# Setting the causal mask on the exponentials with VectorE, in place of adding it to the scores with TensorE

### Which function is being tuned?

```python
def attn(x, W_qkv, W_out):
    B, S, D = x.shape
    qkv = jnp.einsum('bsd,ndh->bnsh', x, W_qkv)
    q, k, v = jnp.split(qkv, 3, axis=-1)
    attn = jnp.einsum('bnqh,bnkh->bnqk', q, k) / sqrt(64)
    mask = -1e10 * (1.0 - jnp.tril(jnp.ones((S, S))))
    attn = jax.nn.softmax(attn + mask, axis=-1)
    out = jnp.einsum('bnqk,bnkh->bnqh', attn, v)
    out = out.reshape(B, -1, S)
    return jnp.einsum('bds,nhd->bsd', out, W_out)

def ffn(x, w1, b1, w2, b2):
    return jax.nn.relu(x @ w1 + b1) @ w2 + b2

x = x + attn(layernorm(x), W_qkv, W_out)
x = x + ffn(layernorm(x), w1, b1, w2, b2)
```

### What was edited?

The four matmuls per diagonal step that add -1e10 to the masked scores are gone. Exp is taken of unmasked scores, and VectorE then takes, in place, the minimum of the first 128 columns of p (both heads, 128x256 bf16) and a triangle that holds zero where p must vanish and the greatest bf16 number elsewhere. The first half-product with V of a diagonal step waits for VectorE (`dve_p`) and no longer for ScalarE. VectorE does the mask of step n ahead of its other work of that step. All three order tables are different. The mask tensor has 162 columns in place of 290.

```diff
 ORDER = """
-    ppfff - fffab ff
-    pppppppp ff ffff ab ff pp pppp pppppppp
-    ppfff ff fffa bfff ffp pfpppp pppp ppff pppp pp
-    pppp ppffff
-    ffff aff bfff ffpp fpppp pppp ppfpf pfff pppp fff
-    ffpp pff pff pf f ppppppp
+    ppff ff fabf ffpp
+    ppppppf ff ff abf ff pp pppp ppfpp
+    fpppfp ppfff ff fffa bfff ffpp pppp ppppfp pppf pp
+    pp ppppfppff
+    fff fff afbf fff pppppp ppp fffp fffp ffp ffff
+    fff fpp pppp ppp p pppppppp
 """.split()
...
+DIAG = [si for si in range(NST) if STEPS[si][1] >= 4 * STEPS[si][0]]
...
             def score(n):
...
-                if qlo == 128 * j:
-                    if n == 0:
-                        e.wait_ge(mask_in, 16)
-                    for i in range(2):
-                        for h in range(2):
-                            mm = e.matmul(
-                                AP(arena, (bank + h) * 512 + off + 64 * i, [[AR, 128], [1, 64]]),
-                                maskd[h * 64:(h + 1) * 64, 128 * i:128 * i + 128],
-                                identb[h * 64:(h + 1) * 64, h * 64:(h + 1) * 64],
-                                start=False, stop=True, skip_group_check=True)
                 mm.then_inc(pe_s)
...
-                        if h == 0 and i == off // 128 and k == 0:
+                        if h == 0 and i == off // 128 and k == 0 and j >= 4 * qb:
+                            at(mm, dve_p, DIAG.index(n % NST) + 16 * pair + 1)
+                        elif h == 0 and i == off // 128 and k == 0:
                             at(mm, act_p, n + 1)
...
+            def mask(n):
+
+                ps = AP(p_sb, (n % NP) * 1024, [[NP * 1024, 128], [512, 2], [1, 128]])
+                at(e.tensor_tensor(
+                    ps, ps, AP(maskd, 0, [[162, 128], [0, 2], [1, 128]]), op=ALU.min
+                ), act_p, n + 1).then_inc(dve_p)
...
             for n in range(NSTEP + 1):
+                if n < NSTEP and n % NST in DIAG:
+                    mask(n)
                 for what, i in ITEMS[n]:
...
-    maskd = np.triu(np.full((128, 128), NEG, dtype=np.float32), 1).reshape(2, 64, 128)
-    maskd = np.concatenate([np.concatenate([maskd[0], maskd[1]], axis=1)] * 2, axis=0)
+    maskd = np.triu(np.full((128, 128), 3.3895313892515355e38, dtype=np.float32))
```

More of the change, by code:

```diff
@@ L25 @@
 EPS = 1e-5
-NEG = -1e10
 STEPS = [(qb, j) for qb in range(4) for j in range(4 * qb + 4)]
@@ L48 @@
 ORDER = """
-    ppfff - fffab ff
-    pppppppp ff ffff ab ff pp pppp pppppppp
-    ppfff ff fffa bfff ffp pfpppp pppp ppff pppp pp
-    pppp ppffff
-    ffff aff bfff ffpp fpppp pppp ppfpf pfff pppp fff
-    ffpp pff pff pf f ppppppp
+    ppff ff fabf ffpp
[4 more added lines that the diff above has]
+    fff fpp pppp ppp p pppppppp
 """.split()
 ORDER_6 = """
[L57 to L62, removed]
+    ppfffff fff ab f
+    pppppp ppffff - ab f pp ppp fpfpppp
+    pppppp f - afbf ff ppfp pffpp pppfp ppp pp
+    p ppfpppf
+    ppp ffff a b fppp ppp vpvv pppp pppv v
+    vvp ppvpp pppp - pp ppppp
 """.split()
 ORDER_7 = """
[L65 to L70, removed]
+    ppvvvvvvvvab - fff ppfppppfppfff
+    fff ffa bfff pp pppp pv vvv vpv
+    vvpp pppppp ffff ffff afb fff ppfpfffp pp pppp ppp
+    pp pp
+    ppppppp v - vvavb - vpp pppp ppppp pvppv pp
+    vpp pppp - p p pppppp
 """.split()
@@ L125, in build_program @@
     identf_d = nc.dram_tensor("identf", [128, 128], F32, kind="ExternalInput")
-    maskd_d = nc.dram_tensor("maskd", [128, 290], F32, kind="ExternalInput")
+    maskd_d = nc.dram_tensor("maskd", [128, 162], F32, kind="ExternalInput")
     y_d = nc.dram_tensor("y", [S, D], F32, kind="ExternalOutput")
@@ L142, in build_program @@
         identb = sb("identb_sb", [128, 128], BF16)
-        maskd = sb("maskd_sb", [128, 290], BF16)
+        maskd = sb("maskd_sb", [128, 162], BF16)
         b1c_sb = sb("b1c_sb", [128, NWW], F32)
@@ L238, in build_program @@
         dve_k, dve_o, dve_t = sem("dve_k"), sem("dve_o"), sem("dve_t")
-        dve_v = sem("dve_v")
+        dve_v, dve_p = sem("dve_v"), sem("dve_p")
         dve_h1, dve_y = sem("dve_h1"), sem("dve_y")
@@ L569, in o_tokens @@
                             obf_sb[r:r + 64, ep % 2, 4 * h + i, :],
-                            maskd[r:r + 64, 256:288],
+                            maskd[r:r + 64, 128:160],
                             start=(turn == 0 and i == 0), stop=True, skip_group_check=True)
@@ L861, in vector @@
                 wbq_sb[:, :, :], AP(wtmp_sb, 0, [[256, 128], [1, 256], [0, 2]]),
-                AP(maskd, 288, [[290, 128], [0, 256], [1, 2]]))
+                AP(maskd, 160, [[162, 128], [0, 256], [1, 2]]))
             for n in range(NSTEP + 1):
+                if n < NSTEP and n % NST in DIAG:
+                    mask(n)
                 for what, i in ITEMS[n]:
```

### What does the profiler show before the change?

The page is one execution under the profiler, slowest core; times in us unless marked ns, Lnnn a source line. Parts: engine busy times, 40 slices in busy tenths (PEclk is TensorE's granted clock), DMA queues, the critical chain, the costliest instruction groups (busy, mean ns, idle before and its releaser), DMA issues.

```text
span 859.2 us, 22045 instructions; the slowest of 8 cores (848.6 to 859.2 us)
## 1 busy us (share of the span) xinstructions
PE 804.0 (94%) x9808; PEld 419.8 (49%) x9808; DVE 306.2 (36%) x493; ACT 325.6 (38%) x420; POOL 155.2 (18%) x245
## 2 busy tenths in 40 slices
PE   2999989989899998996999999999999999999998
PEld 1445455655456564664444444444444444444443
DVE  4750234333334433543653006530046410244200
ACT  3563578978799898894010000100000100000000
POOL 0133000445455553003140000400002200000000
PEclk9999999999999999996999999999999999999999
DMA  8999921577666665017734112441114320144010
GB/s 272 294 147 126 118 56 28 47 93 70 91 78 75 80 77 103 4 52 245 249 145 147 37 49 90 146 143 64 37 72 149 143 78 37 37 148 146 13 49 37
DMA packets 32990, 87.53 MB, mean 102 GB/s; under 512 B 6272, under 2 KB 15616, under 8 KB 27904
## 3 DMA queue, kind: packets, MB, share of 16 engines
q0 software_dynamic: 20224, 24.24, 23.2%
q1 hardware_dynamic: 12672, 61.89, 20.6%
HBM read 101.42 MB, written 25.17 MB: 147 GB/s over the span
## 4 chain that ended last, share of the span: by engine, by line
PE 86%; DMA 4%; issue 3%; ACT 2%; DVE 2%; DVEq 1%; SPq 0%; ACTq 0%
PE arena L670 26%; PE arena L646 24%; PE arena L455 10%; PE arena L548 9%; PE arena L512 7%; PE arena L411 4%; DMA x_sb<-x 2%; DMA wstage<-w1b 2%; ACT p_sb L751 2%; PE arena L432 1%; PE arena L567 1%; PE arenab L389 1%; DVE obf_sb L815 1%; PE arena L524 1%; PE arena L488 1%
## 5 line engine op out<-in xcount | busy, mean ns | idle before, releaser
L751 ACT ACTIVATE p_sb<-arena 128x1024 bf16<-128x1024 f32 (+1 forms) x320 | 261.7, 920 | 33.9 <-PE arena L512 18.0
L646 PE MATMUL arena<-lnf_sb,wstage 128*128 128x512 bf16 x1024 | 225.9, 381 | 4.0 <-DMA wstage<-w1b 2.6
L646 PEld LDWEIGHTS arena<-lnf_sb,wstage 128*128 128x128 bf16 x1024 | 99.9, 98 | 123.9 <-issue 7.6
L455 PE MATMUL arena<-lnf_sb,wstage 64*128 64x512 bf16 x896 | 132.5, 381 | 3.3 <-issue 3.3
L894 DVE TENSOR_SCALAR h_sb<-arena,b1c_sb 128x512 bf16<-128x512 f32 x128 | 95.6, 747 | 109.2 <-PE arena L646 108.4
L548 PE MATMUL arena<-v_all,p_sb 64*128 64x65 bf16 x4352 | 113.1, 191 | 9.4 <-issue 5.3
L512 PE MATMUL arena<-qpair,kpair 64*128 64x512 bf16 (+3 forms) x640 | 113.8, 351 | 4.6 <-ACT p_sb L751 3.8
L670 PE MATMUL arena<-lnf_sb,h_sb 128*128 128x512 bf16 x512 | 115.7, 379 | 0.0
L670 PE MATMUL arena<-w2hi_sb,h_sb 128*128 128x512 bf16 x512 | 115.7, 379 | 0.0
L548 PEld LDWEIGHTS arena<-v_all,p_sb 64*128 64x128 bf16 x4352 | 88.7, 95 | 39.3 <-PE arena L548 14.6
L908 DVE TENSOR_TENSOR x_sb<-arena,x_sb 128x512 f32<-128x512 f32 x32 | 22.1, 692 | 198.6 <-PE arena L670 198.6
(11 more groups left out here) (50 smaller groups left out, 431.9 us busy)
## 6 DMA issues: line engine op xcount, KB each, us to landing
wstage<-w1b SPq DMA_DIRECT2D x32, 1024.0 KB, 4.8
x_sb<-x SPq DMA_DIRECT2D x16, 512.0 KB, 20.3
w2b<-w POOLq DMA_DIRECT2D x128, 64.0 KB, 2.7
y<-x_sb SPq DMA_DIRECT2D x32, 256.0 KB, 2.0
w1b<-w POOLq DMA_DIRECT2D x16, 256.0 KB, 24.0
w1b<-w POOLq DMA_DIRECT2D x64, 64.0 KB, 4.0
lnf_sb<-w2b SPq DMA_DIRECT2D x2, 2048.0 KB, 13.9
w2hi_sb<-w2b SPq DMA_DIRECT2D x2, 2048.0 KB, 23.1
```

The source lines that it names most:

```text
L455: mm = e.matmul(bankap(6 + isk), AP(wstage, r * 8192 + ((pair - 1) % 4) * 2048 + dc * 256 + isk * 128, [[8 * 1024, 64], [1, 128]]), lnf_sb ...
L646: mm = e.matmul(bankap(ww % 4, TF), AP(wstage, 4 * ((n // 4) % 2) * 1024 + dc * 512 + (ww % 4) * 128, [[8 * 1024, 128], [1, 128]]), lnf2_s ...
L751: at(e.activation(AP(p_sb, (n % NP) * 1024, [[NP * 1024, 128], [512, 2], [1, w]]), AP(arena, 2 * (n % 2) * 512 + off, [[AR, 128], [512, 2] ...
```

### What were the times without the change?

| | before |
|---|---|
| median of 3 runs | 862.14 us (861.87 to 863.17) |
| the profiled execution's own time | 860.7 us |
| its span on the slowest core | 859.2 us |
| TensorE matmul busy | 804.0 us (94%) |
| VectorE busy | 306.2 us (36%) |
| ScalarE busy | 325.6 us (38%) |
| exp (L751), 320 of them | 261.7 us |
| mask matmuls (L524), 512 of them | 29.0 us |
| matmuls with V (L548), 4352 of them | 113.1 us |

### What was expected?

The prediction took TensorE and ScalarE, both nearly full, to limit the attention stage by turns. Its sum was 862.1 - 6.5 + 1 + 0.5 = about 857 us, 8 times in 10 within 853.5 to 861.5.

### Did it help?

The kernel now needs 0.66% less time.

The changed kernel takes 859.19 us as the median of 7 runs, against 863.75 us for the kernel before in 7 runs; the ratio is 0.9934 with a 95% interval of 0.9909 to 0.9959. So it is faster by 0.66% (0.41 to 0.91%), some 5.7 us. The profiled runs show less of that than the medians do: 859.36 us after, 860.7 us before.

A forecast was written before the change was run, and what follows sets the result against it.

The forecast's parts named there:

- What a mask group costs: Attention stage, TensorE: each of 128 mask groups delays the next matmul 0.03 to 0.06 us, 4 to 8 us, near 6.5.
- How much of it reaches the end: Attention stage: half to all of the TensorE time saved, 3 to 6.5 us, should shorten the whole kernel.
- steps that exp limits: Attention stage: where exp is the limit, the saving does not show in TensorE; 0.5 us added to the sum.
- What the mask costs on VectorE: Attention stage, VectorE: 128 added mask operations at 0.3 us each, some 38 us, on an engine with idle time.
- The new wait: Diagonal steps: the product with V now waits for exp plus VectorE's mask; 1 us allowed.
- The rival: VectorE masks queue behind evictions or scaling, 0.25 us at some 32 block ends: about 865 us; slower by over 0.2%: 0.09.
- the term at nothing: Order tables of the attention stage: the sum gave the new tables themselves no time, neither gain nor cost.

### Why was the prediction right, and where its steps were not?

**The main cause.** The change is faster because TensorE, whose time counts over most of the attention stage, no longer runs 512 mask matmuls, and because the new order tables keep the new VectorE work from being waited for. Four variants show the two parts. With the new tables but the masks still on TensorE the kernel took 1.0029 of before (863.40 us), with the change as a whole 0.9934, and with the new tables and no mask at all 0.9939 (854.62 us). With the masks on TensorE made twice it took 1.0094. With the masks on VectorE but the old tables it took 1.0062.

**What a mask group costs.** The prediction read from the timeline that the matmul behind a group starts 0.03 to 0.06 us later for it, and not the 29.0 us of listed busy time, and put 6.5 us on 128 groups. Over all cores it is 57 ns, so 7.3 us, and 116 ns where each group is made twice. Making every group twice added 7.5 us to the mean span of a core. Right, a little low.

**How much of it reaches the end.** The prediction wrote that half to all of it would, and took off 0.5 us for steps that exp limits. In pairs of heads in which TensorE hardly ever stands idle for over 0.7 us about half is hidden: with the new tables in both kernels, such a pair took 34.7 or 34.8 us with the masks on TensorE and 34.3 or 34.5 us with them on VectorE, some 0.4 us less, though 0.91 us of TensorE time is gone from each. Most scores of such a pair start at the same spacing to 0.01 us, and only some at the starts and ends of query blocks come nearer. For eight pairs that makes some 3 us, and it is the part of the gain that the traces pin on the mask matmuls most plainly.

The rest came in the pairs with long waits, and it is mixed with the waits themselves. With the new tables, leaving out the masks on TensorE shortened the four pairs with long waits (the first, third, fourth and seventh of the eight) together by 5.5 us and the three measured others together by 1.1 us (medians over the cores of one profiled execution of each). The masks of four pairs are worth only 3.65 us, so catching up behind a wait, where exp waits for TensorE and each matmul less would count, can't explain it all: on the mean of the cores, the idle stretches in these four pairs fell from 11.1 to 7.2 us. Whether fewer matmuls make those stretches shorter or they fell so by chance of place is open.

**What the mask costs on VectorE.** Forecast 0.3 us each and 38 us in all; measured 288 ns and 33.3 us, for an operation bounded only by rows at 0.17 and 0.69 us. The Trainium skill, VectorE: DVE Perf Modes, section "What auto-detection actually checks", says that a two-source operation on 16-bit tensors with step 1 gets the double rate and no more. The trace agrees as far as it goes: 128x256 in bf16 takes 112 ns more than the 128x16 multiply in float32 (176 ns), 2.1 elements a nanosecond for 240 more; the 128x1024 multiply that reads float32 from PSUM (1225 ns) makes 1.0 a nanosecond by the same reckoning.

**The new wait.** The prediction allowed 1 us for the product with V waiting for the mask. In the changed kernel that wait is 0.2 us in all, and the timeline shows why. Timeline of the changed kernel, the end of one pair and the start of the next:

```profile
193.76 0.38 ACT L744 ACTIVATE p_sb<-arena 128x256 bf16<-128x256 f32 x1
193.87 0.60 DVE L799 TENSOR_TENSOR p_sb<-p_sb,maskd_sb 128x256 bf16<-128x256 bf16 x2 [0.20 <-ACT p_sb L744]
193.89 0.39 PE L513 MATMUL arena<-qpair,kpair 64*128 64x512 bf16 x2
194.12 0.37 PE L539 MATMUL arena<-v_all,p_sb 64*128 64x65 bf16 x14
```

Here VectorE is free as exp delivers the narrow block, does two masks in 0.60 us, and the 14 matmuls with V start without idle time. With the masks on VectorE and the old tables it came to these blocks out of two evictions (0.69 and 0.68 us), and TensorE stood idle for 0.64 us before the same 14 matmuls.

**The rival, and the term at nothing.** The prediction named as its strongest way to a slower kernel that the masks queue behind VectorE's evictions, with 0.25 us more at each of some 32 block ends, about 865 us. That mechanism is real, and the order tables decide over it: with the mask on VectorE and the old tables the kernel took 865.51 us, 1.0062 (1.0037 to 1.0086) of before, and TensorE's matmuls waited 7.5 us for masks. The size came out near the 8 us of the prediction by luck, since it was 13 waits of 0.6 us and not 32 of 0.25 us. With the new tables the wait is 0.2 us in all, where the prediction allowed 1 us.

The sum put nothing on the new tables themselves. With the masks kept on TensorE the kernel with the new tables was slower, 1.0029 (1.0009 to 1.0048), some 2.5 us, though its longer idle stretches may be the reason and not the order. The sum was 6.5 off, 1 on and 0.5 on, 5.0 us in all; what the runs show is 7 to 7.5 off for the masks, some 2.5 on for the kernel with the new tables, and nothing for VectorE, about 5, against 5.7 us measured (3.5 to 7.9). So the mechanism was right, and that the total fits so well is in part luck: the mask matmuls a little too small and the tables at nothing offset each other.

**What stays open.** How much of the gain goes by way of TensorE's long idle stretches was not separated. In the one profiled execution of each, the mean length of the attention stage over the cores fell from 297.8 us before to 295.8 us only, and both have 13 us of TensorE idle stretches longer than 0.7 us in it. With 40 idle transposes put in front of each kernel, to shift the place of all later TensorE instructions, the stage took 296.5 us in the kernel before and 288.7 us in the changed one, with 11.7 and 8.6 us of such stretches. Without the stretches the stage is shorter by 2 us in the first case and by 4.7 us in the second. The whole changed kernel took 0.9934 of before and, with the transposes in both kernels, 0.9905 / 0.9990 = 0.9915. The gain is there at both places, and its size is not known to better than some 2 us.

### What carries over to other kernels?

Work moved from a busy engine to an idle one is free only if the idle engine reaches it in time, so look for what stands in front of it in that engine's queue at the moments of least slack (here two evictions of 0.69 us ahead of a mask of 0.29 us), and reorder for that: move and order have to be changed together, since either alone made this kernel slower (1.0062 and 1.0029 of before). For a group of overlapping instructions take the delay of the next instruction, not the listed busy time: 57 ns a group and 7.3 us here, where the page lists 29.0 us. And where a gain is as small as this one, try it at a second place in the instruction stream: with 40 idle transposes ahead, the attention stage of the changed kernel took 288.7 us in place of 295.8 in the profiled executions, and the gain read 0.85% in place of 0.66%.

### What did the runs show of the hardware?

TensorE's long idle stretches with no releaser ("issue") come in the instruction stream at places that repeat modulo 127 matmuls, with their weight loads: 689, 2214, 3102 and 5389 matmuls into the changed kernel on most cores, and 689, 2341, 3102 and 3358 into the one with 40 matmuls more, where quite other work stands there. They are 0.8 to 4.3 us long, and most come where the DMA engines are full (median DMA share in them 1.0), though a few come at a share near 0. Busy time by stretch of the kernel before (length, busy us and count of TensorE, its weight loads, VectorE, ScalarE, GpSimd, then granted clock, DMA share, GB/s):

```profile
106.00:110.00 4.00, 0.85 (x40) 0.57 (x32) 0.02 (x1) 1.78 (x2) 0.00 (x0) 1.00 1.04 150
110.00:114.00 4.00, 3.94 (x45) 1.70 (x47) 1.61 (x3) 2.05 (x2) 0.00 (x0) 0.58 0.65 157
114.00:118.00 4.00, 4.00 (x108) 2.39 (x106) 0.69 (x1) 3.79 (x4) 0.00 (x0) 0.99 0.09 32
```

TensorE's timeline of the kernel before, in the first of these stretches:

```profile
109.94 0.74 PE L548 MATMUL arena<-v_all,p_sb 64*128 64x65 bf16 x21 [3.15 <-issue]
```

TensorE stands 3.15 us with a DMA share of 1.04, and the DMA records say that it waits for its own instructions. Part 3 of the page lists a queue for them, before and after:

```profile
q8 instruction: 77, 1.26, 0.6%
...
q8 instruction: 73, 1.20, 0.6%
```

Each of its packets has 16384 bytes, and 19616 matmuls and weight loads before and 18592 after, by 254 to a packet, make 77.2 and 73.2 packets. All 43 such waits of the kernel before (94 to 392 us, all cores) and all 39 of the changed kernel end 1.0 to 2.3 us after the landing of one of these packets, 1.4 us in the median; the wait above ends 1.3 us after one. That packet started late, at 107.49 us, when TensorE had stood for 0.7 us, and took 1.1 us. Each core takes 51 to 56 of these packets in the stage, and 3 to 7 of them come with such a wait.

The Trainium skill, Runtime: NRT & Kernel Launch, section "Instruction fetch mechanics", says that instructions come in blocks of 256 by a DMA queue that the sequencer drives, and that crossing a block is mostly hidden. The first agrees with the period of 127 matmuls and 127 weight loads. The second holds for most packets here and not for 3 to 7 of each core's, which cost 0.8 to 4.3 us each.

After that wait the granted clock is 0.58 of full speed in the next 4 us and 0.99 in the 4 us after, so most of that stretch was run at 1.2 GHz and not 2.4. In the changed kernel the same view shows it behind another wait:

```profile
218.00:222.00 4.00, 1.77 (x66) 1.21 (x63) 1.49 (x5) 2.11 (x3) 1.58 (x4) 1.00 1.26 134
222.00:226.00 4.00, 3.67 (x52) 1.87 (x53) 1.61 (x3) 2.30 (x3) 0.98 (x2) 0.70 0.67 64
226.00:230.00 4.00, 4.00 (x78) 2.00 (x76) 1.24 (x2) 3.72 (x4) 1.97 (x4) 0.87 0.49 50
```

TensorE was busy 1.77 us of 4 and ran the next 4 us at a granted clock of 0.70: 52 matmuls there, where 143 ran in the 4 us from 230 us on at full clock, though of other kinds. In this kernel a pair of heads with such a wait takes some 35 to 42 us in place of 34.3.
